# One transformer layer on one core: a 64-row query map and GpSimd additions in the first projections, and an unrolled output projection of attention 2

### What is the reference?

```python
x = x + layernorm(attn1(layernorm(x)))       # latent attention, 16 heads of 16, latent size 32
x = x + layernorm(ffn(layernorm(x)))         # attention 2, then 8 experts, top 2
# attn1:
q_lat = q @ q2l_w.T + q2l_b;  k_lat = k @ kv2l_w.T + kv2l_b
q_lat = q_lat * cos + rotate_half(q_lat) * sin       # the same for k_lat
q_for_k = q_lat @ wqk_w.T + wqk_b                    # per head, 32 x 32: the query map
att = causal_softmax(q_for_k @ k_lat.T * L ** -0.5)
# ffn, after its attention o:
h = layernorm(x + o @ w_o, g1, b1)                   # the output projection of attention 2
probs = softmax(h @ wg)                              # then the experts
```

### What was edited?

In the first projections the map takes 64 rows (four heads) at a time and gives both parities of the result on 128 columns, so a query tile's halves are stored by heads. GpSimd does the second rotation addition of each tile and both subtractions of the key residual. The output projection of attention 2 is written out for all eight chunks, has its own PSUM tiles for the first transposes, forms the attended transposes up to three chunks ahead, and normalises with scale and shift on ScalarE. The constants' widths change accordingly. In the second half of the diff the removed lines are left out, since they stand in full above.

```diff
-    wqk_blocks = np.stack([blocks(wqk[po::2, pi::2].T) for po in range(2) for pi in range(2)], 1)
+    wqk_blocks = np.zeros((8, HD, 2, 4, L), np.float32)
+    for h in range(8):
+        for pi in range(2):
+            wqk_blocks[h, :, pi, h % 4, :] = np.concatenate([wqk[po::2, pi::2].T for po in range(2)], 1)
+    wqk_bias = np.concatenate([i["L0_attn_wqk_b"][po::2] for po in range(2)])
...
-            def rotate(ck, half, r):
+            def rotate(ck, half, r, first):
                 w, g, n = r // 2, r % 2, 4 * ck + r
                 dve.wait_ge(pair_ready, n + 1)
+                if not (first and r < 2):
+                    dve.wait_ge(rot_ready[1], n - 1)
                 cos, sin = (rope[:, k, half * CH:(half + 1) * CH] for k in range(2))
                 for k, (e, table) in enumerate(((0, cos), (1, sin), (1, cos), (0, sin))):
                     nc.vector.scalar_tensor_tensor(out=prod[:, r % 2, k], in0=ps_pair[r % 2][e][:, :], scalar=blat[:, w, e, g:g + 1],
                                                    in1=table, op0=ALU.add, op1=ALU.mult).then_inc(products, 1)
-                dve.wait_ge(products, 4 * (n + 1))
-                nc.vector.tensor_tensor(rot[:, r % 2, 0], prod[:, r % 2, 0], prod[:, r % 2, 1], ALU.subtract).then_inc(rot_ready, 1)
-                nc.vector.tensor_tensor(rot[:, r % 2, 1], prod[:, r % 2, 2], prod[:, r % 2, 3], ALU.add).then_inc(rot_ready, 1)
+                if w == 0 and not first:
+                    dve.wait_ge(lo_ready[1], 2 * (2 * ck - 1 + g))
+                dve.wait_ge(products, 4 * n + 2)
+                nc.vector.tensor_tensor(rot[:, r % 2, 0], prod[:, r % 2, 0], prod[:, r % 2, 1], ALU.subtract).then_inc(rot_ready[0], 1)
 
             def low(ck, r):
-                w, n = r // 2, 4 * ck + r
+                n = 4 * ck + r
                 dve.wait_ge(hi_ready, 2 * (n + 1))
                 for e in range(2):
-                    hi, lo = out[:, r, 0, e, :].bitcast(F32), out[:, r, 1, e, :]
-                    if w == 0:
-                        nc.vector.scalar_tensor_tensor(out=lo, in0=ps_q[e][:, :], scalar=wqk_bias[:, e:e + 1], in1=hi,
-                                                       op0=ALU.add, op1=ALU.subtract).then_inc(lo_ready, 1)
-                    else:
-                        nc.vector.tensor_tensor(lo, rot[:, r % 2, e], hi, ALU.subtract).then_inc(lo_ready, 1)
+                    nc.vector.scalar_tensor_tensor(out=out[:, r, 1, e, :], in0=ps_q[e][:, :], scalar=wqk_bias[:, 0:1], in1=out[:, r, 0, e, :].bitcast(F32),
+                                                   op0=ALU.add, op1=ALU.subtract).then_inc(lo_ready[0], 1)
 
             def finish(b, half, first, ahead):
                 ck = 2 * b + half
-                rotate(ck, half, 0)
-                rotate(ck, half, 1)
+                rotate(ck, half, 0, first)
+                rotate(ck, half, 1, first)
                 low(ck, 0)
                 ahead()
                 low(ck, 1)
-                rotate(ck, half, 2)
-                rotate(ck, half, 3)
-                low(ck, 2)
-                low(ck, 3)
+                rotate(ck, half, 2, first)
+                rotate(ck, half, 3, first)
                 if not first:
                     dve.wait_ge(v_left, 16 * ck)
                 for j in range(NT):
@@ -416,6 +422,32 @@
                     nc.vector.tensor_tensor(vt[:, j, :], ps_t[j // 2][:, (j % 2) * C:(j % 2 + 1) * C], bv, ALU.add).then_inc(v_used, 1)
 
             over_chunks_ahead(dve, begin, finish)
+
+        @block.gpsimd
+        def _(pool):
+            def chunk(b, half, first):
+                ck = 2 * b + half
+
+                def add(r):
+                    w, g, n = r // 2, r % 2, 4 * ck + r
+                    pool.wait_ge(products, 4 * (n + 1))
+                    if w == 1:
+                        pool.wait_ge(lo_ready[0], 2 * (2 * ck + g + 1))
+                    elif not first:
+                        pool.wait_ge(lo_ready[1], 2 * (2 * ck - 1 + g))
+                    nc.gpsimd.tensor_tensor(rot[:, r % 2, 1], prod[:, r % 2, 2], prod[:, r % 2, 3], ALU.add).then_inc(rot_ready[1], 1)
+
+                def low(r):
+                    pool.wait_ge(hi_ready, 2 * (4 * ck + r + 1))
+                    for e in range(2):
+                        nc.gpsimd.tensor_tensor(out[:, r, 1, e, :], rot[:, r % 2, e], out[:, r, 0, e, :].bitcast(F32), ALU.subtract).then_inc(lo_ready[1], 1)
+
+                for r in range(4):
+                    add(r)
+                for r in range(2, 4):
+                    low(r)
+
+            over_chunks(pool, chunk)
...
                 if w == 0:
-                    act.wait_ge(q_ready, 2 * ck + r + 1)
+                    act.wait_ge(q_ready, 2 * (2 * ck + r + 1))
                 else:
-                    act.wait_ge(rot_ready, 2 * (n + 1))
+                    for e in range(2):
+                        act.wait_ge(rot_ready[e], n + 1)
                 if not first:
                     act.wait_ge(out_left[r], 64 * ck)
                 for e in range(2):
                     if w == 0:
-                        ins = nc.scalar.activation(out[:, r, 0, e, :], ps_q[e][:, :], ACT.Identity, bias=wqk_bias[:, e:e + 1])
+                        ins = nc.scalar.activation(out[:, r, 0, e, :], ps_q[e][:, :], ACT.Identity, bias=wqk_bias[:, 0:1])
                     else:
                         ins = nc.scalar.copy(out[:, r, 0, e, :], rot[:, r % 2, e])
...
                 def apply_wqk(r):
                     n = 4 * ck + r
-                    pe.wait_ge(rot_ready, 2 * (n + 1))
+                    for e in range(2):
+                        pe.wait_ge(rot_ready[e], n + 1)
                     if r == 1:
-                        pe.wait_ge(lo_ready, 2 * n)
+                        pe.wait_ge(lo_ready[0], 2 * (2 * ck + 1))
                     elif not first:
-                        pe.wait_ge(lo_ready, 2 * (n - 2))
-                    for o in range(2):
-                        for e in range(2):
-                            last = nc.tensor.matmul(ps_q[o][:, :], wqk[:, o, e, :], rot[:, r % 2, e], start=(e == 0), stop=(e == 1))
-                    last.then_inc(q_ready, 1)
+                        pe.wait_ge(lo_ready[0], 2 * 2 * ck)
+                    for e in range(2):
+                        for a in range(2):
+                            part = slice(a * P // 2, (a + 1) * P // 2)
+                            last = nc.tensor.matmul(ps_q[a][:, :], wqk[part, e, :], rot[part, r % 2, e], start=(e == 0), stop=(e == 1))
+                            if e == 1:
+                                last.then_inc(q_ready, 1)
...
     ps_t = [t.psum(f"af_t{n}", [P, CH]) for n in range(2)]
+    ps_o = [t.psum(f"af_o{n}", [P, CH]) for n in range(2)]
     ps_y = [t.psum(f"af_y{n}", [P, CH]) for n in range(2)]
     ps_l = t.psum("af_l", [P, NT, E])
...
     with nc.Block() as block:
         @block.sync
         def _(sp):
...
+            def load_o(c):
+                if c < chunks:
+                    if c >= 2:
+                        sp.wait_ge(turned, CC * (c - 1))
+                    sp.dma_start(oc[:, c % 2], os[c]).then_inc(o_in[c % 2], 16)
+
+            def load_n1(c):
+                if c < chunks:
+                    if c >= 2:
+                        sp.wait_ge(y_used, 2 * (c - 1))
+                    sp.dma_start(nc1[:, c % 2], n1t[c]).then_inc(n_in[c % 2], 16)
+
+            load_o(0)
+            load_n1(0)
+            load_o(1)
+            load_n1(1)
+            load_o(2)
+            load_o(3)
+            load_n1(2)
+            for c in range(chunks):
+                sp.wait_ge(h_ready, c + 1)
+                sp.dma_start(ht[c], hc[:, c % 2]).then_inc(h_left[c % 2], 16)
+                load_o(c + 4)
+                load_n1(c + 3)
+            for k in range(2):
+                sp.wait_ge(h_left[k], 16 * B)
 
         @block.vector
         def _(dve):
...
+            def take_y(c):
+                k = c % 2
+                dve.wait_ge(n_in[k], 16 * (c // 2 + 1))
+                if c > 0:
+                    dve.wait_ge(yn_ready, NT * c)
+                for i in range(2):
+                    dve.wait_ge(y_ready, 2 * c + i + 1)
+                    nc.vector.tensor_tensor(y[:, 2 * i:2 * i + 2], ps_y[i][:, :].rearrange("p (j n) -> p j n", j=2),
+                                            nc1[:, k, 2 * i:2 * i + 2], ALU.add).then_inc(y_used, 1)
+                dve.wait_ge(y_used, 2 * (c + 1))
+                for j in range(NT):
+                    nc.vector.bn_stats(stats[:, k, j], y[:, j, :]).then_inc(stats_done, 1)
+                dve.wait_ge(stats_done, NT * (c + 1))
+                for j in range(NT):
+                    nc.vector.bn_aggr(mv[:, k, j], stats[:, k, j]).then_inc(var_ready, 1)
+
+            def scale_and_shift(c):
+                k = c % 2
+                dve.wait_ge(std_ready, c + 1)
```

(196 more changed lines are left out.)

### Where does the old version spend its time?

One profiled execution on the slowest core, in us unless ns is written; L12 is line 12 of the kernel. 1 busy time (PEld: TensorE's weight loads), 2 busy tenths in 40 slices (PEclk: granted clock), 3 DMA queues, 4 the chain that ended last, 5 costly groups with the idle time before them and its releaser, 6 DMA issues. The chain is left out here.

```text
span 2446.5 us, 38046 instructions
## 1 busy us (share of the span) xinstructions
PE 2011.5 (82%) x12152; PEld 1343.0 (55%) x12153; DVE 1491.4 (61%) x4189; ACT 1064.2 (43%) x2354; POOL 392.6 (16%) x469
## 2 busy tenths in 40 slices
PE   5888659999999969719999999987500999999954
PEld 3444335555555546405555555546400889999843
DVE  3888657887777526308777777825632444444437
ACT  0111106666666733203666666662122333333345
POOL 0000011111111124210111111110075000000064
PEclk9999859999999989857999999997655999999977
DMA  3555465555555136674565543304286111111155
GB/s 113 165 170 169 153 144 106 110 122 122 120 122 112 21 105 214 193 188 97 165 165 158 156 117 110 97 12 139 71 288 225 40 51 51 43 51 44 38 180 172
DMA packets 228698, 300.97 MB, mean 123 GB/s; under 512 B 89760, under 2 KB 169632, under 8 KB 227024
## 3 DMA queue, kind: packets, MB, share of 16 engines
q1 hardware_dynamic: 218192, 265.51, 39.8%
q0 software_dynamic: 8064, 27.47, 3.3%
q10 hardware_dynamic: 2304, 6.29, 1.2%
HBM read 184.69 MB, written 113.25 MB: 122 GB/s over the span
## 5 line engine op out<-in xcount | busy, mean ns | idle before, releaser
L1812 ACT ACTIVATE a_p<-a_st 128x512 f32<-128x512 f32 (+3 forms) x1536 | 680.6, 495 | 396.5 <-PE a_st L1847 382.8
L1741 DVE CUSTOM_DVE_ANT_0 a_kept<-a_r,mask 128x128 f32<-128x128 f32 (+3 forms) x1024 | 455.2, 485 | 143.6 <-PE a_r L1829 143.3
L1847 PE MATMUL a_st<-a_q,a_k 98*128 98x512 f32 (+3 forms) x1536 | 526.2, 384 | 17.4 <-DMA a_q<-a_mrow 6.1
L1829 PE MATMUL a_r<-a_k,a_q 96*128 96x512 f32 (+3 forms) x1536 | 453.5, 374 | 101.4 <-DMA a_k<-k_high 92.8
L1847 PEld LDWEIGHTS a_st<-a_q,a_k 98*128 98x128 f32 x1536 | 282.5, 189 | 238.4 <-ACT a_p L1812 176.1
L1829 PEld LDWEIGHTS a_r<-a_k,a_q 96*128 96x128 f32 x1536 | 292.1, 199 | 180.9 <-DMA a_k<-k_high 93.6
L1744 DVE TENSOR_REDUCE a_mx<-a_r 128x1 f32<-128x512 f32 x512 | 329.2, 685 | 84.3 <-PE a_r L1829 80.1
L1866 PE MATMUL a_o<-a_p,a_v 128*32 128x512 f32 (+3 forms) x3072 | 338.0, 513 | 0.0
L1723 POOL TENSOR_SCALAR_AFFINE_SELECT a_p<-a_p 128x512 f32<-128x512 f32 x256 | 162.3, 634 | 944.5 <-ACT a_p L1812 944.5
L1271 ACT ACTIVATE ex_gelu<-ex_h,bb 128x256 f32<-128x256 f32 x320 | 125.5, 476 | 125.8 <-PE ex_h L1213 125.8
L1213 PE MATMUL ex_h<-ex_xh,w_high 128*128 128x256 f16 x640 | 175.5, 274 | 0.2 <-issue 0.2
(11 more groups left out here) (182 smaller groups left out, 2355.6 us busy)
## 6 DMA issues: line engine op xcount, KB each, us to landing
a_q<-q_high SPq DMA_DIRECT2D x240, 128.0 KB, 3.5
a_k<-k_high SPq DMA_DIRECT2D x240, 128.0 KB, 3.7
sw<-w_dram SPq DMA_DIRECT2D x16, 1024.0 KB
a_k<-k_low SPq DMA_DIRECT2D x120, 128.0 KB, 3.8
a_q<-q_low SPq DMA_DIRECT2D x120, 128.0 KB, 3.8
sorted_rows<-a_zeros POOLq DMA_DIRECT2D x8, 1280.0 KB, 6.6
ex_xc<-sorted_rows SPq DMA_DIRECT2D x40, 256.0 KB, 2.8
expert_rows<-ex_yc SPq DMA_DIRECT2D x40, 256.0 KB, 2.2
```

What stands on the lines that cost most here:

```text
L1741: nc.vector.tensor_tensor_reduce(kept[:, n % BANKS, 0:width], scores, mask[:, 512 - width:512], 1.0, 3 * MASKED, ALU.add, ALU.max, best).t ...
L1812: nc.scalar.activation(prob[:, h, u % KEPT, 0:width], ps_st[s % 3][:, 0:width], ACT.Exp, scale=scale / copies).then_inc(p_ready, 1)
L1829: return nc.tensor.matmul(ps[e][:, 0:width], part_of(0, g, h, 0, depth)[:, qt * P:(qt + 1) * P], part_of(1, g, h, 0, depth)[:, k0 * P:k0 * ...
L1847: nc.tensor.matmul(ps_st[s % 3][:, 0:width], part_of(1, g, h, 0, depth + 2)[:, j * P:(j + 1) * P], part_of(0, g, h, 0, depth + 2)[:, q0:q0 ...
```

### How long did it take before?

| | us |
|---|---|
| median of 3 runs | 2457.76 |
| lowest and highest | 2452.79, 2458.34 |
| the profiled execution's own time | 2448.23 |
| its span in the trace | 2446.5 |
| TensorE busy | 2011.5 (82%) |
| VectorE busy | 1491.4 (61%) |
| ScalarE busy | 1064.2 (43%) |
| GpSimd busy | 392.6 (16%) |

### What was predicted before the run?

The order of the work, with TensorE and VectorE each waiting for the other, was taken to bound the first projections. From 2457.8 us, 38 saved there, 3 given back and 10 saved in the output projection gave 2412, likely 2388 to 2436.

### Faster or slower?

| | before | after |
|---|---|---|
| median (4 runs each) | 2455.28 us | 2395.3 us |
| lowest and highest | 2451.13, 2458.34 | 2392.75, 2396.01 |
| the profiled execution's own time | 2448.23 | 2396.01 |
| its span in the trace | 2446.5 | 2394.3 |

What follows compares the result with a forecast made beforehand.

Steps and rivals of the forecast that it cites:

- The map: First projections: the query map's 64-row halves overlap, so it needs about 4.4 us of TensorE a chunk instead of 8.9.
- VectorE: First projections: eight operations a chunk go to GpSimd (under 10 us there); VectorE falls by 5.5 us to about 20.
- at the stage's end: End of the first projections: the slower GpSimd subtractions give back about 3 us.
- The chunk: First projections: about 26 us instead of 30.85, thus 4.7 saved in each of eight, 38 us in all.
- the waits left over: First projections: in-order waits remain and bring a chunk to about 26 us, with TensorE needing some 23 to 24.
- 28 without overlap: First projections: if the map's 64-row halves do not overlap, TensorE needs 28 us a chunk.
- The output projection: Attention 2's output projection: three chunks in flight remove most VectorE waits for products; 1.3 us a chunk, 10 in all.
- the limit it was feared to be: Output projection of attention 2: TensorE, at a partly low clock, comes close to being the limit; no separate size.
- The detour over ScalarE: Output projection of attention 2: taking the norm over ScalarE gives some of the gain back; no separate size.
- The other side: First projections: GpSimd and VectorE block each other, some 33 us a chunk; nothing won in output projection: 2475 us; slower: 0.05.
- The sum: Whole kernel: 2457.8 - 38 + 3 - 10 = 2412 us, likely within 2388 to 2436.

### Why was the prediction right, and which terms it mis-sized?

The main cause of the 60 us: in the first projections TensorE and VectorE take turns, and the work of both became shorter. Traced, the stage fell from 265.7 to 221.6 us. With the 64-row map alone it fell by 30.2 us, with GpSimd's additions and subtractions alone by 18.3, with both by 43.9; the kernel with both and the old output projection took 2411.75 us. The new output projection gave 12.8 us more by the traces. The attentions between gave 7.4 back, which is left open below.

- **The map.** The prediction halved the map by letting its 64-row halves overlap, 8.9 us a chunk to 4.4. That held: 3.98 us in two maps of 1.99. With both halves put on the same rows, the map took 3.70 us, as long as the 3.60 of the map with all 128 rows. The 8.9 us it halved were not all work, though: at full clock the two maps of before take 7.2, and 1.8 is the low clock of the first. That the clock would come back was not argued, so that 4.4 lay so near 3.98 is in part luck. The Trainium skill (TensorE: Matmul & The Clock Gate, "Why this matters for your kernels") says that small matmuls in distinct row groups run concurrently, while one with few rows takes as long as one with all; the durations of 1.99, 3.70 and 3.60 us agree.
- **VectorE.** Taking 5.5 us off it for a floor of about 20 was right (20.36). GpSimd was to need under 10 us a chunk and needed 11.1, because its additions took 1.57 us and not 1.2. In mid-stage its subtractions are off the path, but at the stage's end they cost: from VectorE's last value addition to the first load of the keys' low part in attention 1 are 19.9 us instead of 15.0, where 3 more were forecast. GpSimd's last subtraction ends 5.1 us after that addition began; before, VectorE had done all four ahead of it.
- **The chunk.** It was forecast at 26 us and came to 24.7; over eight chunks that is 10 of the 17 us by which the whole forecast was off. The mis-sized term is TensorE's own work. The rows of before give it as 26.9 less 4.5, so 22.4 us, and 22.25 were measured, but it was written as 23 to 24; the waits left over, 2.45 us, were sized about right. (Its figure of 28 without overlap has no row behind it either, as 26.9 would have stayed.) What it never priced, in either direction, is the clock. Before, TensorE waited 3.9 us for the first rotation of each later chunk and the map behind it took 5.39 us (6.44 in the second chunk) at a granted clock of 0.67, while the second map, same instructions, took 3.60 at 1.00. After, the wait is 1.24 us and the clock is 1.00 in all but the first chunk. So of the 6.15 us that a chunk lost, 1.8 came from the clock, 3.2 from the map at full clock, and 1.5 from shorter waits, less some 0.3 of small changes.
- **The output projection.** The forecast was 1.3 us a chunk and 10 in all, and 2.1 and 12.8 were measured. TensorE was not the limit it was feared to be: it still waits 0.82 us a chunk for the normed rows. By its figures it would have been at the clock of before, when it was busy 9.12 us a chunk at a mean of 0.84; after, it is busy 7.41 of 8.52 us at 1.00, and the products that VectorE had waited for fell from 5.28 to 3.70 us. The detour over ScalarE did give time back, 8 us: with the norm put back on VectorE the stage took 79.2 us instead of 87.0.
- **The other side.** VectorE and GpSimd do hold each other up, which was the strongest way to a slower kernel. But it costs tenths of a microsecond an instruction here, not the length of all eight, and VectorE's subtractions keep their mean (687 ns after, the longest 802; 692 before). That one of them seldom comes behind a subtraction of GpSimd is a matter of timing: with GpSimd's part alone, two of VectorE's subtractions fell behind GpSimd's and took 1.72 and 1.80 us.
- **The sum.** 2412 us was forecast, 2395.3 measured, within the range of 2388 to 2436, and on the side of the terms above: 38 - 3 for the first projections was 44, 10 for the output projection 13. Another 2.5 us is the start of the sum, 2457.8, where the median of before is now 2455.28.

Left open: the attentions, whose code is untouched, took 7.4 us more in the trace of after. Restoring the places of the constants did not bring it back (560.7 us in attention 2), nor did the query layout of before in attention 1 (572.5 us). In attention 2 it is otherwise: the two kernels with the 128-row map took 556.8 and 556.6 us, the six with the 64-row map 560.7 to 570.1. Of the 4.4 us there, 3.9 lie ahead of the first matmul, which waits for loaded keys and comes 7.6 us after the load that opens the stretch instead of 3.7; what delays it was not shown. In all eight traces attention 1 took 570.1 to 573.7 us, and before has the shortest. The traced execution of before was itself 7 us under its median; whether that is this difference was not shown.

### What carries over to other kernels?

Where two engines take turns, shortening either pays, and shortening both pays nearly the sum: the 64-row map alone was worth 30 us in its stage, the offload alone 18, and both 44. The map alone left chunks of 26.3 us at the full clock with VectorE busy for 25.6 of them, so the next step had to be on the other engine. When estimating, look at what follows an idle gap of TensorE as well as at the gap: behind waits of 3.8 to 4.0 us the map was slow in all seven chunks, behind waits up to 1.3 us in none of the changed kernel's, and behind 2.2 to 3.1 us it went either way, so such a gain is a chance and no certainty. Off-loading to an idle engine is only worth it off the chain: the GpSimd additions paid, while the norm on ScalarE lengthened the chain from gain to gain and cost 8 us.

### What was not expected of the hardware?

GpSimd's additions were slow only where they met VectorE's subtraction, which reads both inputs from SBUF. In the changed kernel's timeline:

```profile
125.39 0.68 DVE L400 TENSOR_TENSOR lp_rot<-lp_prod 128x512 f32<-128x512 f32 x1
125.66 1.54 POOL L438 TENSOR_TENSOR lp_rot<-lp_prod 128x512 f32<-128x512 f32 x1 [0.29 <-DVE lp_prod L395]
...
128.74 0.68 DVE L400 TENSOR_TENSOR lp_rot<-lp_prod 128x512 f32<-128x512 f32 x1
...
129.36 1.27 POOL L438 TENSOR_TENSOR lp_rot<-lp_prod 128x512 f32<-128x512 f32 x1 [2.16 <-DVE lp_prod L395]
```

The addition that began 0.41 us before VectorE's subtraction ended took 1.54 us; the one that began 0.06 us before took 1.27. The other 30 of the changed kernel began 0.35 to 0.59 us before and took 1.47 to 1.71. With GpSimd's part alone, five additions met no such subtraction and took 1.26 us each. The other way round it was worse: with both halves of the map on the same rows, a VectorE subtraction begun 1.11 us before GpSimd's ended took 1.66 us. The Trainium skill (SBUF — State Buffer, "SBUF: two separate sides") has it that an instruction of VectorE with two SBUF inputs and one of GpSimd that reads SBUF share a port pair as an exclusive lock, where the one that starts first holds the other up. The durations agree: 0.27 us more for an overlap of 0.41, and 0.98 more for one of 1.11.

The low clock cost about as much as the work beside it: with both halves of the map on the same rows TensorE had 1.71 us more in each map, 3.4 a chunk, but a chunk took 7.3 us more than in the changed kernel, at a granted clock of 0.84 over the stage instead of 0.95. In the chunk that begins its first map at 118.78, 1.4 us of the rest lie in that map and 1.9 in the pair behind it. That the added work lowered the clock is not shown: it is one execution, and its clock was lower in untouched stages too.
